# Routing by 16-bit one-hots with one token number, the slot table unravelled by products, and a shared down projection in f16 parts

## The diff under test

The shared expert's down projection takes its hidden values and weights as f16 high and low parts: three f16 products in place of one f32 product. ScalarE makes the high part of the hidden values, GpSimd the low part, and GpSimd splits the weights once, which come padded to three blocks of 128 rows. The routing's digits become 16-bit integers and its one-hots f16, with the experts of a group innermost; the token's place and tile are one f16 number (negative for the second half of the tiles), multiplied in by ScalarE. The table has 8 columns per group and low digit in place of 16. At the end it is spread over eight tiles and multiplied with eight 0/1 matrices on TensorE, which replaces the store, the load and the transposition. The buffers of the expert stage lie in tensors of the loop that are free by then (a renaming that is left out below).

```diff
@@ TensorE
             def shared_down(b, p, t):
                 bank_free(pe, b, f"so{t}")
-                pe.wait_ge(sem("su_read"), b + 1)
-                o, q = g_bank(f"so{t}")[:, 0:H], slice(64 * t, 64 * t + 64)
-                pe.matmul(o, hs[:, 128 * t:128 * t + 128], wsd_s[:, 0, :], start=True, stop=False)
-                pe.matmul(o, hs[q, T:T + P], wsd_s[q, 1, :], start=False, stop=True, tile_position=(64 * t, 0)).then_inc(sem(f"so{t}"), 1)
+                if t == 0:
+                    pe.wait_ge(sem("hs_lo"), b + 1)
+                o = g_bank(f"so{t}")[:, 0:H]
+                for part, cols in ((0, slice(128 * t, 128 * t + 128)), (1 + t, slice(T, T + P))):
+                    mm = split3(o, (hs_hi[:, cols], hs_lo[:, cols]), (wd_hi[:, part, :], wd_lo[:, part, :]), part == 0, part > 0)
+                mm.then_inc(sem(f"so{t}"), 1)
...
-                            ex8 = slice(16 * gr + 8 * half, 16 * gr + 8 * half + 8)
-                            mm = pe.matmul(g_bank("cmp")[64 * half:64 * half + 64, 128 * gr:128 * gr + 128],
-                                           hi_hot[:, t, ex8, :].rearrange("p e a -> p (e a)"),
-                                           tok_hot[:, t, ex8, :, :].rearrange("p e w b -> p (e w b)"),
+                            mm = pe.matmul(g_bank("cmp")[64 * half:64 * half + 64, 64 * gr:64 * gr + 64],
+                                           hi_hot[:, t, 2 * gr + half, :], tok_hot[:, t, 2 * gr + half, :],
                                            start=t == 0, stop=t == 1, tile_position=(0, 64 * half), skip_group_check=True)
...
-            pe.wait_ge(sem("table_in"), 16)
-            pe.transpose(bank[0][:, 0:PAIRS], tab_r[:], ident[0:PAIRS, 0:PAIRS]).then_inc(sem("table_t"), 1)
+            pe.wait_ge(sem("tab_r"), 1)
+            pe.wait_ge(sem("dig"), 11)
+            for i in range(8):
+                mm = pe.matmul(bank[0][:, 0:PAIRS], unravel[:, i, :, :].rearrange("p r b -> p (r b)"),
+                               tab_r[:, i, :, :].rearrange("p g e -> p (g e)"), start=i == 0, stop=i == 7)
+            mm.then_inc(sem("table_t"), 1)
@@ SyncE
-            sp.dma_start(wsd_s[:, 0, :], wsd[0:P]).then_inc(sem("s_in"), 16)
-            for half in range(2):
-                sp.dma_start(wsd_s[64 * half:64 * half + 64, 1, :], wsd[P:P + 64]).then_inc(sem("s_in"), 16)
+            sp.dma_start(wsd_s[:], wsd).then_inc(sem("s_in"), 16)
...
-            sp.wait_ge(sem("tab_u"), 1)
-            sp.dma_start(table_d.rearrange("(g p b) -> p g b", g=4, p=P), tab_u[:]).then_inc(sem("table_out"), 16)
-            sp.wait_ge(sem("table_out"), 16)
-            sp.dma_start(tab_r[:], table_d.rearrange("(g p) -> g p", p=P)).then_inc(sem("table_in"), 16)
@@ ScalarE (hidden_high after squares 3, token_hots after variance_copy)
+            def hidden_high(b, p):
+                act.wait_ge(sem("su_read"), b + 1)
+                need(act, sem("so1"), b)
+                act.copy(hs_hi[:], hs[:]).then_inc(sem("hs_hi"), 1)
+
+            def token_hots(b, p):
+                act.wait_ge(sem("lo_hot"), b + 1)
+                need(act, sem("cmp"), b)
+                for t in range(2):
+                    hot = act.activation(tok_hot[:, t, :, :], lo_hot[:, t, :, :], ACT.Identity, scale=token[:, t:t + 1])
+                hot.then_inc(sem("tok_hot"), 1)
@@ GpSimd (hidden_low after masks 3; digit_tables and split_down between the steps 0 and 1)
+            def split_down():
+                pool.wait_ge(sem("s_in"), 16 * 5)
+                pool.tensor_copy(flat3(wd_hi[:]), flat3(wsd_s[:])).then_inc(sem("setup"), 1)
+                pool.wait_ge(sem("setup"), 9)
+                pool.tensor_tensor(flat3(wd_lo[:]), flat3(wsd_s[:]), flat3(wd_hi[:]), ALU.subtract).then_inc(sem("setup"), 1)
+            def hidden_low(b, p):
+                pool.wait_ge(sem("hs_hi"), b + 1)
+                need(pool, sem("so1"), b)
+                pool.tensor_tensor(hs_lo[:], hs[:], hs_hi[:], ALU.subtract).then_inc(sem("hs_lo"), 1)
@@ VectorE
-                dve.scalar_tensor_tensor(pos_f[:], ch, -1024.0, g_bank("pos")[:, 0:128], ALU.mult, ALU.add).then_inc(sem("pos_read"), 1)
+                dve.scalar_tensor_tensor(pos_i[:], ch, -1024.0, g_bank("pos")[:, 0:128], ALU.mult, ALU.add).then_inc(sem("pos_read"), 1)
...
-            def slots(b, p):
-                dve.wait_ge(sem("pos_read"), b + 1)
-                dve.tensor_scalar(pos_i[:], pos_f[:], 1024.0, None, ALU.add).then_inc(sem("pos_i"), 1)
...
+            def short_digits(b, p):
+                dve.wait_ge(sem("digits"), b + 1)
+                dve.tensor_copy(pos_d[:].rearrange("p w e -> p (w e)"), pos_w[:].rearrange("p w e -> p (w e)")).then_inc(sem("pos_d"), 1)
             def one_hots(b, p):
...
-                for dst, src in ((hi_hot, pos_hi), (lo_hot, pos_lo)):
-                    hot = dve.tensor_tensor(dst[:].rearrange("p t e d -> p (t e) d"), src[:].unsqueeze(2).to_broadcast([P, 2 * E, 8]),
-                                            numbers, ALU.is_equal)
+                for dst, src, number in ((hi_hot, pos_d[:, 1, :], dig_hi), (lo_hot, pos_d[:, 0, :], dig_lo)):
+                    hot = dve.tensor_tensor(dst[:].rearrange("p t g (d e) -> p (t g) d e", d=8),
+                                            src.rearrange("p (g e) -> p g e", e=8).unsqueeze(2).to_broadcast([P, 16, 8, 8]),
+                                            number[:].unsqueeze(1).to_broadcast([P, 16, 8, 8]), ALU.is_equal)
                 hot.then_inc(sem("lo_hot"), 1)
-            def token_hots(b, p):
-                dve.wait_ge(sem("lo_hot"), b + 1)
-                dve.wait_ge(sem("tile_no"), b + 1)
-                dve.tensor_scalar(tok_hot[:, :, :, 0, :].rearrange("p t e d -> p (t e) d"),
-                                  lo_hot[:].rearrange("p t e d -> p (t e) d"), cst[:, C_P1:C_P1 + 1], None, ALU.mult)
-                for t in range(2):
-                    hot = dve.tensor_scalar(tok_hot[:, t, :, 1, :], lo_hot[:, t, :, :], tile_no[:, t:t + 1], None, ALU.mult)
-                hot.then_inc(sem("tok_hot"), 1)
...
+            dve.tensor_tensor(tab_r[:], place, half, ALU.mult).then_inc(sem("tab_r"), 1)
             dve.wait_ge(sem("table_t"), 1)
-            dve.tensor_copy(slot_tok[:], bank[0][:, 0:PAIRS]).then_inc(sem("slots"), 1)
-            dve.tensor_copy(slot_f[:], bank[0][:, 0:PAIRS]).then_inc(sem("slots"), 1)
+            ids = bank[0][:, 0:PAIRS]
+            dve.tensor_scalar(tab_t[:], ids, 0.0, float(NT // 2), ALU.is_lt, ALU.mult)
+            dve.tensor_scalar(tab_u[:], ids, -1.0, None, ALU.mult)
+            chain(dve.tensor_scalar(tab_e[:], ids, 0.0, cst[:, C_DUMP:C_DUMP + 1], ALU.is_equal, ALU.mult))
+            chain(dve.tensor_tensor(tab_u[:], ids, tab_u[:], ALU.max))
+            chain(dve.scalar_tensor_tensor(tab_t[:], tab_t[:], -1.0, tab_e[:], ALU.add, ALU.add))
+            dve.tensor_tensor(slot_tok[:], tab_u[:], tab_t[:], ALU.add).then_inc(sem("slots"), 1)
+            dve.tensor_tensor(slot_f[:], tab_u[:], tab_t[:], ALU.add).then_inc(sem("slots"), 1)
```

More of the change, by code:

```diff
@@ L23 @@
 F32, F16, BF16 = mybir.dt.float32, mybir.dt.float16, mybir.dt.bfloat16
-I32, U32 = mybir.dt.int32, mybir.dt.uint32
+I16, I32, U32 = mybir.dt.int16, mybir.dt.int32, mybir.dt.uint32
 ALU = mybir.AluOpType
@@ L45 @@
 C_ID, C_BLK, C_TRI, C_ONE = 0, 128, 160, 288
-C_DIAG, C_IOTA, C_P1, C_DUMP, C_LOW = 416, 424, 432, 433, 441
-C_N = 442
+C_DIAG, C_DLO, C_DHI, C_DUMP, C_LOW, C_TOK = 416, 424, 432, 440, 441, 442
+C_ROW, C_HALF = 474, 490
+C_N = 498
 def constants():
@@ L58, in constants, with padded @@
     c[:, C_ONE:C_ONE + P] = 1.0
[L59 to L64, removed]
-    return c
+    a, e = p % 64 // 8, p % 8
+    c[:, C_DIAG:C_DIAG + 8] = e[:, None] == np.arange(8)
+    c[:, C_DLO:C_DLO + 8] = np.arange(8)
+    c[:, C_DHI:C_DHI + 8] = np.arange(8) - 128
+    c[:, C_DUMP] = NT + 1 + p
+    c[:, C_LOW] = -2.0 * NT * (p < 64)
+    tile = np.arange(2 * NB)
+    place = p[:, None] + 1 + P * (tile % NB)
+    c[:, C_TOK:C_TOK + 2 * NB] = np.where(tile < NB, place, -place)
+    for half in range(2):
+        c[:, C_ROW + 8 * half:C_ROW + 8 * half + 8] = (e[:, None] % 2 == half) & (a[:, None] == np.arange(8))
+        c[:, C_HALF + 4 * half:C_HALF + 4 * half + 4] = (p[:, None] // 64 == half) & (e[:, None] // 2 == np.arange(4))
+    return c
+def padded(w):
+    out = np.zeros((P, 3, H), np.float32)
+    out[:, 0] = w[0:P]
+    out[0:64, 1] = w[P:P + 64]
+    out[64:P, 2] = w[P:P + 64]
+    return out
 class Step:
@@ L76, in batch, with flat3 @@
         return self.n + offset, (self.parity + offset) % 2
+def flat3(ap):
+    return ap.rearrange("p i h -> p (i h)")
 def need(eng, sem, count):
@@ L139, in block_kernel @@
         s_lo = sb("s_lo", [P, 2, 448], F16)
-        wsd_s = sb("wsd_s", [P, 2, H])
+        wsd_s = sb("wsd_s", [P, 3, H])
+        wd_hi = sb("wd_hi", [P, 3, H], F16)
+        wd_lo = sb("wd_lo", [P, 3, H], F16)
         st1 = sb("st1", [P, 2, 6])
```

(134 more changed lines are left out.)

1 line of the change is left out of this document (removed).

## The program it belongs to

```python
# attention, per batch of 256 tokens, 16 heads of 16
q, k = layer_norm(q * gamma + beta) * D ** -0.5, layer_norm(k * gamma + beta)
attn = where(tril, einsum('bqhd,bkhd->bhqk', q, k) ** 2, 0)
o = einsum('bhqk,bkhd->bqhd', attn, v) / (sum(attn) + EPS)
x = x + o @ Wo.T
# experts, on xf = layernorm(x)
scores = softmax(xf @ gate_w.T); topk_w, topk_idx = top_k(scores, 6)
buf_tok[expert, position] = token         # position: how many came before, 64 slots
gx = xp[buf_tok]                          # empty slots read a row of zeros
eo = (silu(g) * u) @ down_proj * buf_w    # g, u from gx @ gate_up_proj
routed = zeros.at[buf_tok].add(eo)
shared = silu(xf @ shared_gate_w.T) * (xf @ shared_up_w.T) @ shared_down_w.T
x = x + routed + shared
```

## Where the time went without the edit

| | before |
|---|---|
| median of three runs | 544.21 us (542.55 to 544.83) |
| the profiled execution | 544.49 us, span 542.5 us |
| PE busy | 457.7 us (84%), 4625 matmuls |
| DVE busy | 374.0 us (69%) |
| ACT busy | 258.1 us (48%) |
| POOL busy | 196.3 us (36%) |
| chain that ended last | PE 69%, DVE 12%, issue 6%, ACT 5%, DMA 3% |

### One profiled run, no edit

The page is one execution under the profiler, slowest core; times in us unless marked ns, Lnnn a source line. Parts: engine busy times, 40 slices in busy tenths (PEclk is TensorE's granted clock), DMA queues, the critical chain, the costliest instruction groups (busy, mean ns, idle before and its releaser), DMA issues.

```text
span 542.5 us, 13202 instructions
## 1 busy us (share of the span) xinstructions
PE 457.7 (84%) x4625; PEld 300.3 (55%) x4625; DVE 374.0 (69%) x1168; ACT 258.1 (48%) x657; POOL 196.3 (36%) x240
## 2 busy tenths in 40 slices
PE   1667899999999999999999999877528888888870
PEld 0334576676666666666766766554214555555540
DVE  4635368889889889889889879775835555555510
ACT  1254575675575665655755755620003344433420
POOL 3023233333423423422432332300025167677444
PEclk9978999999999999999999999996555999999996
DMA  7424524534525415416327346222325699999422
GB/s 199 127 81 123 155 72 130 156 105 142 156 73 168 153 60 184 135 63 198 109 90 222 97 130 197 74 89 87 105 58 159 175 229 238 248 243 230 69 32 30
DMA packets 92884, 73.17 MB, mean 135 GB/s; under 512 B 6686, under 2 KB 91816, under 8 KB 92840
## 3 DMA queue, kind: packets, MB, share of 16 engines
q1 hardware_dynamic: 86696, 64.09, 39.2%
q0 software_dynamic: 6144, 8.51, 8.5%
HBM read 47.12 MB, written 26.39 MB: 136 GB/s over the span
## 4 chain that ended last, share of the span: by engine, by line
PE 69%; DVE 12%; issue 6%; ACT 5%; DMA 3%; POOL 1%; SPq 1%; POOLq 0%; DVEq 0%; ACTq 0%
PE bank L650 6%; PE bank L426 6%; PE bank L394 6%; PE bank L439 5%; PE bank L513 5%; PE bank L396 5%; PE bank L395 5%; PE bank L625 4%; PE bank L539 4%; PE bank L538 4%; PE bank L451 3%; PE bank L411 3%; DVE e_h L1197 2%; PE bank L412 2%; PE bank L430 2%
## 5 line engine op out<-in xcount | busy, mean ns | idle before, releaser
L795 POOL TENSOR_SCALAR_AFFINE_SELECT a_sq<-a_sq 128x512 f32<-128x512 f32 x128 | 90.0, 714 | 195.2 <-ACT a_sq L670 192.5
L670 ACT ACTIVATE a_sq<-bank 128x384 f32<-128x384 f32 x256 | 107.0, 501 | 26.5 <-PE bank L412 26.2
L837 POOL DMA_INDIRECT out_x<-x_all,idx_s x32 | 50.3, 1573 | 43.8 <-ACT x_all L769 36.5
L829 POOL DMA_INDIRECT x_all<-rows_d,slot_tok x32 | 31.1, 973 | 41.7 <-DVE slot_f L1167 32.3
L394 PE MATMUL bank<-x_hi,w_hi 128*128 128x256 f16 x128 | 37.9, 296 | 6.0 <-DVE x_lo L898 2.8
L650 PE MATMUL bank<-x_all,a_sq 128*128 128x256 f32 x160 | 40.7, 385 | 1.1 <-ACT x_all L759 1.1
L1189 DVE SCALAR_TENSOR_TENSOR e_t<-e_th,bank 128x96 f32<-128x96 f32 x32 | 8.1, 254 | 48.6 <-ACT e_th L749 46.7
L426 PE MATMUL bank<-a_sq,v_w 128*32 128x256 f32 x512 | 40.9, 391 | 0.5 <-POOL a_sq L795 0.4
L711 ACT CAST x_hi<-bank 128x512 f16<-128x512 f32 x16 | 9.4, 586 | 64.5 <-PE bank L439 64.5
L395 PE MATMUL bank<-x_hi,w_lo 128*128 128x256 f16 x128 | 37.7, 295 | 0.0
L396 PE MATMUL bank<-x_lo,w_hi 128*128 128x256 f16 x128 | 37.7, 294 | 0.0
(11 more groups left out here) (171 smaller groups left out, 1206.5 us busy)
## 6 DMA issues: line engine op xcount, KB each, us to landing
w_gu<-in_wgu SPq DMA_DIRECT2D x32, 384.0 KB, 4.2
k_stack_d<-k_hl SPq DMA_DIRECT2D x32, 256.0 KB, 2.5
q_st<-q_stack_d SPq DMA_DIRECT2D x32, 256.0 KB, 3.5
k_st<-k_stack_d SPq DMA_DIRECT2D x16, 512.0 KB, 4.9
w_dn<-in_wdn SPq DMA_DIRECT2D x32, 192.0 KB, 4.8
rows_d<-row SPq DMA_DIRECT2D x16, 320.0 KB, 2.8
x_all<-in_x SPq DMA_DIRECT2D x16, 256.0 KB, 4.7
q_stack_d<-q_hl SPq DMA_DIRECT2D x16, 256.0 KB, 2.1
```

Source lines behind the costliest of these rows:

```text
L670: sq = act.activation(a_sq[:, h % 8, :], S_BANK[h % 4][:, 0:384], ACT.Square)
L795: m = pool.affine_select(out=a, in_=a, pattern=[[0, 2], [0, 2], [1, P]], compare_op=ALU.is_ge, fill=0.0, base=0, channel_multiplier=-1)
L837: pool.indirect_dma_start(out=out_rows, out_offset=bass.IndirectOffsetOnAxis(ap=idx_s[:, k:k + 1], axis=0), in_=o_s[k % (2 * GROUP)], in_o ...
```

## On the chip

The edit saved 2.5% of the run time.

The changed kernel takes 531.58 us (median of four, 528.95 to 532.32) against 544.52 us (542.55 to 545.48): a ratio of 0.975, 95% interval 0.971 to 0.979. It is faster by 13 us where 23 were forecast, and 531.58 lies above the range of 514 to 530. The profiled execution took 528.95 us, the lowest of the four, with a span of 527.2 us.

What follows compares the result with a forecast made beforehand. TensorE was taken to bound the loop over batches. Savings of 18 us (fourteen batches), 4 (last two) and 3 (tail), less 2 for the start, gave 23 us off 544.2: 521 us, 8 times in 10 between 514 and 530.

Steps and rivals of the forecast that it cites:

- Only what leaves TensorE's step counts: Loop over batches: TensorE, busy 20.79 of 20.87 us a step, bounds it, so only work taken off TensorE saves time.
- 18 us in the loop: Fourteen batches at full clock: f16 down projection saves 1.2 us a step, compaction perhaps 0.1 more; about 18 us.
- the smaller compaction: Each loop step: compaction with half the columns may add 0.1 us to the saving.
- The price of the f16 parts: Shared down projection: twelve f16 matmuls at 0.11 us, 1.31 us a step, replace four f32 matmuls, 2.52 us.
- The 4 us for the last two batches: Last two batches, taken to run at half clock: f16 down projection saves about 2 us each, 4 us in all.
- The tail's 3 us for the routing: Last routing: the table's trip through memory goes, smaller table and cheaper one-hots gain 1 to 3 us; 3 us taken.
- The table's way by products: Last routing: eight f32 products, about 2.2 us, replace the trip through memory, 1.75 and 1.73 us, and one transposition.
- The start: Before the loop: GpSimd splits padded weights before an early step's masks and the load doubles; 2 us lost.
- The way to slower that the prediction named: Loop: ScalarE's token product and GpSimd's subtraction delay the values, two us in 14 steps, about 555 us; slower by over 0.5%: 0.03.

## Afterwards

### Why the prediction was wrong

The main cause of the gain is the routing and not the f16 products: with the f32 down projection put back in the changed kernel it took 535.15 us, 10 us under the kernel before, and the f16 parts took 3.6 us more off. The main cause of the shortfall is a new wait of TensorE in every step, 0.7 us long.

**"Only what leaves TensorE's step counts" was the step that failed.** The prediction took TensorE's 20.79 busy microseconds in a step of 20.87 for a bound that falls with its work, and counted 1.2 us a step for f16 products in the shared down projection, 18 us in the loop. The work did shrink: the projection took 1.42 us in place of 2.52. But the step fell from 20.87 only to 20.25 and 20.5 us in turn. The rows of the second normalisation go from the output projection to TensorE's transpositions through VectorE, GpSimd and VectorE again, while TensorE does other work. The timeline of the kernel before shows that way in one step; the output projection ends at 227.22 (L955 is the residual, L981 the rows, L439 the transpositions):

```profile
228.54 0.66 DVE L955 TENSOR_TENSOR x_all<-x_all,bank 128x512 f32 x1
...
231.66 0.73 DVE L981 TENSOR_SCALAR row<-x_all,mv,rs 128x256 f32 x2
...
232.64 0.66 PE L439 MATMUL bank<-cst,row 128*128 128x128 f32 x4
```

The rows are ready 5.17 us behind the projection, and the transpositions begin 5.42 us behind it, with TensorE at work all the time. In the next step the rows take 5.25 us. In the kernel after, the transpositions begin 0.15 us after the rows are ready; by that, the chain in the kernel before was hidden with about 0.1 us or less to spare. With 1.1 us less work it is not hidden. In the kernel after VectorE begins 0.14 us behind the projection in place of 1.32, but the rows are ready only 0.2 to 0.3 us earlier, after 4.94 us. The transpositions begin after 5.09 us in place of 5.42, 0.7 us later than TensorE's work alone would let them. These 0.3 us, and 0.2 us for the smaller compaction (0.57 to 0.37 us, where 0.1 was allowed), make up the 0.5 us by which the step fell. Three runs show it. With one group of value products moved ahead of those transpositions, and nothing else, the changed kernel took 525.65 us in place of 531.58, and a step 19.75 us without a gap. With the f32 projection put back in the changed kernel, the wait was gone and a step took 20.6 us, at 535.15 us in all. And the same move of value products in the kernel before made it slower, 550.89 us against 545.16.

**The price of the f16 parts** was nearly right as work (1.31 us forecast, 1.42 measured), and far off as time: 3.6 us on top of the routing change, where about 17 in the loop (14 batches of 1.2 us) and 4 in the last two batches were counted.

**The 4 us for the last two batches did not come.** The prediction had the down projections of the last two batches run at half clock and the f16 parts save 2 us in each. It misread the trace of the kernel before: only its last down projection ran at half clock (382.30 to 386.98). The one before it took 2.91 us, with most of its pieces at 0.63 to 0.70:

```profile
368.00 0.70 PE bank L538 x2
...
369.96 0.95 PE bank L539 x2
```

With the f32 projection put back in the changed kernel, the last steps were no longer (73.7 us against 75.3). There the last two down projections ran at a granted clock of 1.00 and 0.90 (2.58 and 2.79 us), and the chain of waits held neither of them: they run beside the routing, which sets the end.

**The tail's 3 us for the routing were too few.** The last steps and the routing became 7 us shorter with the whole change and 8.5 with the routing alone, at higher granted clocks than before (0.84 and 0.90 against 0.80), so that some of it, by estimate nearly 3 us of the 8.5, is the clock's. The prediction counted the routing once, after the last batch. In the trace of the kernel before VectorE's one-hots and token products were on the chain in three of the last steps:

```profile
347.38 1.23 DVE lo_hot L1074
...
364.51 1.23 DVE lo_hot L1074
...
390.84 1.23 DVE lo_hot L1074
392.10 0.49 DVE tok_hot L1082
```

**The table's way by products gained almost nothing.** The store, the load and a transposition (about 3.8 us) went, and the eight products took 3.60 us, where 2.2 were estimated from four transpositions at the same clock: each transposition is one instruction of 0.28 us, but each f32 product there is two of 0.22 us. From the start of the table's reduction to the first gather it is 6.76 us (379.93 to 386.69) after 7.19 (395.08 to 402.27).

**The start cost nothing that shows**, where 2 us were allowed for splitting the weights: in the profiled executions it took 68.8 to 71.6 us up to the first shared-expert product in the five kernels that split the weights, and 69.3 to 71.0 us in the three that do not. GpSimd splits them (1.78 and 1.64 us) in time in which it would wait for ScalarE's squares.

**The way to slower that the prediction named**, ScalarE's token product and GpSimd's subtraction holding back the values for 555 us in all, was half seen. ScalarE's token product ahead of the last squares does hold back the masks, but moving it behind them took only 0.19 us off a step (527.06 us). GpSimd's subtraction stands nowhere on the chain of waits of the changed kernel. The 555 us did not follow from the prediction's words: 2 us net in each of 14 steps are 28 us, not the 11 us by which 555 lies above 544. In sum the f16 parts were forecast some 17 us too high (21 against 3.6) and the routing some 6 us too low (4 against 10); the errors partly cancel, by luck, which is why 531.58 us is close to the range's end.

### What to carry to other kernels

An engine that is busy for 99% of a step bounds it only as long as the chains beside it stay hidden. Before counting work off that engine, add up the longest chain that leaves it and returns, as it will be after the change, and the work that the engine does meanwhile now: the smaller of the saving and their difference is what the step gives. Here they were 5.1 and 5.4 us, so that 1.1 us of saving gave 0.3. Where a saving turns into a wait, moving independent work of the engine into the gap may get it back, but only where the gap is: the same move in the kernel without one cost 1%.

### What the runs showed of the hardware

A tiny operation of VectorE waited for GpSimd. VectorE's eps is an addition on two numbers of each partition; one source line in the kernel before and in the kernel after (minimum, median, maximum in ns):

```profile
L974 DVE TENSOR_SCALAR ve<-mv x16: 101/105/587, 63.9 to 369.1; 128x2 f32<-128x2 f32 x16
```

```profile
L1045 DVE TENSOR_SCALAR ve<-mv x16: 168/584/589, 63.0 to 357.8; 128x2 f32<-128x2 f32 x16
```

The timeline of the kernel after shows it beside the masks (L854) of one step:

```profile
203.05 1.40 POOL L854 TENSOR_SCALAR_AFFINE_SELECT a_sq<-a_sq 128x512 f32<-128x512 f32 x2 [1.61 <-ACT a_sq L696]
203.14 0.58 DVE L1095 COPY top<-top 128x12 f32<-128x12 f32 x1
...
203.89 0.58 DVE L1045 TENSOR_SCALAR ve<-mv 128x2 f32<-128x2 f32 x1
...
204.56 0.69 POOL L867 TENSOR_TENSOR rs<-ve,mhalf 128x2 f32<-128x2 f32 x1
```

The masks end at 204.45 us and the addition at 204.47. In 14 of the 16 steps of the kernel after, the addition's end lay 0.02 us behind a mask's, and it took 0.24 to 0.59 us; in the other two it took 0.17. In the kernel before the same was so only in the first two steps, where it took 0.24 and 0.59 us. The copy of 12 numbers at 203.14 likewise takes 0.58 us and ends with the first of the two masks; in the kernel before, in a step where the last masks had ended 0.36 us earlier than the addition began, the same two took 0.14 and 0.10 us. Lighter VectorE work brought these operations forward into the masks, and so they gave back part of what the chain of the new wait had gained by VectorE's earlier start. That GpSimd's instruction is what holds them is read from the ends that coincide; no run took the masks away. The Trainium skill, page "SBUF — State Buffer", section "SBUF: two separate sides", says that the pair of ports that VectorE and GpSimd share is an exclusive lock: of a GpSimd operation and a VectorE operation in a two-port performance mode (or with two inputs in SBUF), the one which starts first "gets the pair for the whole instruction". The ends that coincide agree with that; that the addition and the copy ran in such a mode is not shown by a run here.

Three f16 products of 256 columns take 0.33 us together in the chain of waits at full clock (0.11 us each), one f32 product of the same shape 0.63 us, as two instructions.
